# Attention heads divided in channel layout, moved by transfers instead of TensorE transposes

### What is the reference?

```python
x = _L0_cond_ref(...)   # adapter: x + Wu'(relu(Wd' x + bd)) + bu, Wd', Wu' made from cond
x = _L1_cond_ref(...)   # x + down(quantised(value * gelu(gate))) of a conditioned RMS norm
x = _L2_cond_ref(...)   # layer norm, plus tanh(cond @ lin_w.T + lin_b), times weight, plus bias

def _attention(x, W_q, W_k, W_v, W_o):          # N_HEADS = 16, d_head = 16
    q, k, v = split(x @ W_q.T), split(x @ W_k.T), split(x @ W_v.T)
    attn = softmax(scale * einsum('bnqd,bnkd->bnqk', q, k), axis=-1)
    o = einsum('bnqk,bnkd->bnqd', attn, v)
    o = o.transpose(0, 2, 1, 3).reshape(b, l, dm)
    return o @ W_o.T
def _swiglu(x, gate_w, hidden_w, out_w, out_b):
    return silu(x @ gate_w.T) * (x @ hidden_w.T) @ out_w.T + out_b
x = x + (t @ attn_alpha_w.T) * _attention(_ada_rmsnorm(x, t, gamma, beta), W_q, W_k, W_v, W_o)
return x + (t @ ffn_alpha_w.T) * _swiglu(_ada_rmsnorm(x, t, gamma, beta), gate_w, hidden_w, out_w, out_b)
```

### What does the change do?

Both transposes of the heads are gone from PE (`head_transposes`, `out_transposes`). `heads_t` is instead moved by five transfers for each group of four heads: two for the sums of exponentials, three for the numerators, which land in channel layout. The values now stand in rows of (16 values, 16 ones, 16 values), so that a strip of the value product holds 16 rows of numerators and 16 equal rows of sums. VectorE takes reciprocals of the sums: for the first eight heads of 4096 sums laid out as 128 x 32, which go through DRAM and come back spread over 16 rows each; for the last eight of the spread sums, in four pieces. One multiplication for each half of the channels divides, and GpSimd takes over the low part of the first half. The copy of V from one buffer to the other on VectorE (`move_v`) is gone, as there are two V buffers. Projections, norms and entry transposes of the bodies move by some steps. The Q and K stacks are stored in the layout in which they are read, with three copies, and are loaded by 2 transfers for a group of heads instead of 12. In the body NB more filler matmuls run (`keep_busy` 20 and 12 for 16), one quarter of an output product moves from step 5 to step 7, and the last attention body has three fillers of five matmuls. In the first body the order of transfers changes, the last centring comes one step earlier, and the conditioning of the last batch comes after the splitting of the weights. `first_half`, `probs` and small tiles are laid out anew for this. The diff is cut to its core.

```diff
-        k.qk_scratch = nc.dram_tensor("qk_scratch", (NB, 2, 2, 2, P, L), F32,
+        k.qk_scratch = nc.dram_tensor("qk_scratch", (NB, 2, 2, 3, DH, NH // 2, L), F32,
                                       kind="Internal").ap()
         k.alpha_rows = nc.dram_tensor("alpha_rows", (NB, 2 * D), F32, kind="Internal").ap()
+        k.sums_scratch = nc.dram_tensor("sums_scratch", (NB, 2, NH // 2, L), F32,
+                                        kind="Internal").ap()
...
+    k.v = [sb(f"v_{n}", [P, TT, NH // 2, 3, DH], F32) for n in ("even", "odd")]
...
+    alpha_of = lambda b: alpha if b < LAST else probs[:, 0, 0, :].rearrange("p (a d) -> p a d", a=2)
...
+    ENTRY_T = lambda b: (2, 3) if b == 0 else (1, 2) if b == 1 else (0, 1)
+    MODULATE = lambda b: (2, 3) if b == 0 else (2, 2) if b == 1 else (1, 1)
+    ROUND = lambda b: 5 if b == 0 else 3 if b == 1 else 2
+    QK = lambda b: (7, 8, 9, 10) if b == 0 else (5, 6, 9, 10) if b == 1 else (4, 5, 8, 9)
+    V = lambda b: (11, 12) if b < 2 else (10, 11)
+    SPLIT_O = lambda b: (4, 6) if b == 1 else (4, 5)
+    WO = lambda b: (7, 8) if b == 1 else (6, 7)
+    OUT_1 = lambda b: (0, 1, 2, 7) if b == NB else (0, 1, 2, 3)
+    NORM_C = lambda b: (10, 12) if b == NB else (10, 11)
+    EXIT_T = lambda b: (11, 14) if b == NB else (11, 12)
     WO_BANK = lambda b, i: S[:, i, :] if b == LAST else M[i]
-    ENTRY_T, QK, V = (2, 3), (7, 8, 9, 10), (11, 12)
-    OUT_T, WO = lambda b: 2 if b == NB else 4, lambda b: (3, 4) if b == NB else (5, 6)
-    EXIT_T = (11, 12)
-    ENTRY_FILL, OUT_FILL = (M[0], T), (T, M[0])
+    INVERT = lambda b: (3, 4, 4, 5) if b == 1 else (2, 3, 3, 4)
+    INVERT_ROWS = lambda b: 26 if b == 0 else 20
+    TIMES = lambda b: (None if b == 0 else 23, 6 if b == 1 else 5)
+    ENTRY_FILL = (T, M[0])
...
-    DOWN_2, SCALES_3, QUANT_3, QT_3, DOWN_3, CENTRE = 1, 7, (9, 11), 15, 19, (6, 23)
+    DOWN_2, SCALES_3, QUANT_3, QT_3, DOWN_3, CENTRE = 1, 7, (9, 11), 15, 19, (6, 22)
...
-                dst = scratch[b:b + 1] if isinstance(b, int) else scratch[bass.ds(b, 1)]
-                sp.dma_start(dst[:, n // 2, n % 2].rearrange("o h q t -> q (o h) t"),
-                             split[:, n % 2].rearrange("q (h t) -> q h t", h=2))\
-                  .then_inc(qk_out[n % 2], DMA)
+                which, a = divmod(n, 2)
+                dst, own = scratch[b, a, which], split[:, a]
+                both = dst[0:3:1 + which][0:2]
+                sp.dma_start(both.rearrange("s r p t -> (r p) s t"),
+                             own.rearrange("q (s t) -> q s t", s=2)).then_inc(qk_out[a], DMA)
+                sp.dma_start(dst[2 - which].rearrange("r p t -> (r p) t"), own[:, 0:L])\
+                  .then_inc(qk_out[a], DMA)
             def load_stacks(b, g):
                 if g == 0:
                     for slot in range(2):
-                        sp.wait_ge(qk_out[slot], (b + 1) * 2 * DMA)
+                        sp.wait_ge(qk_out[slot], (b + 1) * 4 * DMA)
                 if b == 0:
                     sp.wait_ge(ones_ready, g + 1)
                 wait(sp, st_mm, (b - 1) * STEPS + 8 * g + 8)
-                src = scratch[b:b + 1] if isinstance(b, int) else scratch[bass.ds(b, 1)]
-                for which, dst, parts in ((0, stack_q[g], (0, 0, 1)), (1, stack_k[g], (0, 1, 0))):
-                    for a in range(2):
-                        for i, hl in enumerate(parts):
-                            r = 64 * a + DH * i
-                            rows = src[:, which, a, hl, 32 * g:32 * g + 32, :]
-                            sp.dma_start(dst[r:r + DH, :, :].bitcast(F32),
-                                         rows.rearrange("o (p r) t -> r (o p) t", r=DH))\
-                              .then_inc(stack_in[g], DMA)
+                for a in range(2):
+                    src = scratch[b, a][:, :, :, 2 * g:2 * g + 2, :]
+                    sp.dma_start(k.stack[g][64 * a:64 * a + 3 * DH, :, :, :].bitcast(F32)
+                                 .rearrange("p w j t -> p w (j t)"),
+                                 src.rearrange("w s r j t -> (s r) w (j t)"))\
+                      .then_inc(stack_in[g], DMA)
...
+            def move_heads(b, g):
+                c, r = g // 2, 64 * (g % 2)
+                sp.wait_ge(ht_ready, b * 4 + g + 1)
+                if c and b:
+                    sp.wait_ge(heads_ready, b * 2 + 1)
+                for i, own in enumerate((DH, 5 * DH)):
+                    if c == 0:
+                        sp.dma_start(k.sums_scratch[b, 0, 4 * g + 2 * i:4 * g + 2 * i + 2, :],
+                                     heads_t[own:own + 2 * DH:DH, :]).then_inc(sums_in, DMA)
+                    else:
+                        sp.dma_start(sums[r + 2 * i * DH:r + 2 * (i + 1) * DH, :],
+                                     heads_t[own:own + 2 * DH, :]).then_inc(sums_in, DMA)
+                wait(sp, o_lo[c], b)
+                for to, own, n in ((0, 0, DH), (DH, 3 * DH, 2 * DH), (3 * DH, 7 * DH, DH)):
+                    sp.dma_start(numerators[r + to:r + to + n, c, :],
+                                 heads_t[own:own + n, :]).then_inc(heads_in, DMA)
+            def gather_sums(b):
+                sp.wait_ge(sums_in, (b * 4 + 2) * 2 * DMA)
+                sp.dma_start(head_sums[:, :], k.sums_scratch[b, 0].rearrange("h (x y) -> (h x) y", y=32))\
+                  .then_inc(rows_moved, DMA)
+            def store_inverse(b):
+                sp.wait_ge(inv_ready, b * 5 + 1)
+                sp.dma_start(k.sums_scratch[b, 1].rearrange("h (x y) -> (h x) y", y=32), head_sums[:, :])\
+                  .then_inc(rows_moved, DMA)
+            def spread_inverse(b):
+                sp.wait_ge(rows_moved, (b * 3 + 2) * DMA)
+                wait(sp, heads_ready, b * 2)
+                sp.dma_start(first_inverse(b), k.sums_scratch[b, 1].unsqueeze(1)
+                             .to_broadcast([NH // 2, DH, L])).then_inc(rows_moved, DMA)
...
+                early = sum(step < 8 for step in QK(b))
                 if entry:
-                    for n in range(4):
+                    for n in range(early):
+                        store_qk(b + 1, n)
+                if attend:
+                    move_heads(b, 0)
+                if entry:
+                    for n in range(early, 4):
                         store_qk(b + 1, n)
                 if b == 0:
+                    store_max(b, 2)
                     load_ffn(4)
                     load_ffn(5)
                     sp.dma_start(out_bias[:, :], k.rows[:, R_OUTB, :]).then_inc(params_in, DMA)
-                if attend:
+                elif attend:
                     store_max(b, 2)
                 if entry:
                     load_stacks(b + 1, 0)
+                if attend:
+                    move_heads(b, 1)
+                if b == 0:
+                    store_max(b, 3)
+                if entry:
                     load_stacks(b + 1, 1)
                 if attend:
-                    store_max(b, 3)
+                    gather_sums(b)
+                    store_inverse(b)
+                    if b:
+                        store_max(b, 3)
+                    spread_inverse(b)
                 if entry:
                     load_stacks(b + 1, 2)
+                if b == 0:
+                    store_max(1, 0)
+                if attend:
+                    move_heads(b, 2)
                 if leave:
                     store_out(b - 1, 0)
-                if entry:
+                if entry and b:
                     store_max(b + 1, 0)
...
+                    h, n = 4 * g + j, b * STEPS + 8 * g + 2 * t + j // 2
+                    own = v[b % 2][:, t, h // 2, h % 2:h % 2 + 2, :]
+                    last = pe.matmul(PV[32 * j:32 * j + 32, :], own.rearrange("p a c -> p (a c)"),
+                                     probs[:, n % 3, j % 2, :], start=t == 0, stop=t == TT - 1)
...
-            def head_transposes(b, g):
-                pe.wait_ge(ht_ready, b * 4 + g + 1)
-                claim("T", heads_ready, b * 4 + g + 1)
-                for t in range(TT):
-                    last = pe.transpose(T[:, t * P:(t + 1) * P], heads_t[:, t * P:(t + 1) * P],
-                                        k.ident[:, :])
-                last.then_inc(heads_mm, 1)
-            def out_transposes(b, c):
-                pe.wait_ge(heads_ready, b * 4 + 4)
-                claim(("T", 0)[c], o_lo, b * 2 + c + 1)
-                transposes(OUT_FILL[c], heads, c, o_mm)
             def project_o(b, i):
-                pe.wait_ge(o_hi, b * 2 + 2)
-                pe.wait_ge(o_lo, b * 2 + 2)
+                half = i if b == LAST else 0
+                pe.wait_ge(o_hi, b * 2 + 2 + half)
+                pe.wait_ge(o_lo[0], b + 1)
+                pe.wait_ge(o_lo[1], b + 1 + half)
...
+                    pe.matmul(M[1][:, 0:D], W[0][:, G_QKVO, 0:P], W[0][:, G_QKVO, 0:D],
...
-                    if i == 1 and (leave if g == 0 else attend):
```

(153 more changed lines are left out.)

188 lines of the change are left out of this document (96 added, 92 removed).

### Where does the old version spend its time?

The page is one execution under the profiler, slowest core; times in us unless marked ns, Lnnn a source line. Parts: engine busy times, 40 slices in busy tenths (PEclk is TensorE's granted clock), DMA queues, the critical chain, the costliest instruction groups (busy, mean ns, idle before and its releaser), DMA issues.

```text
span 1129.8 us, 18705 instructions
## 1 busy us (share of the span) xinstructions
PE 1064.7 (94%) x6978; PEld 726.8 (64%) x6978; DVE 717.6 (64%) x1071; ACT 625.3 (55%) x979; POOL 375.0 (33%) x312
## 2 busy tenths in 40 slices
PE   5779999999998889999999999999999999989988
PEld 2137887787865435666666666566666666646778
DVE  1257877676477787666666756766666675665252
ACT  0126776766666666555646645555564664555431
POOL 0024466455430742313212412331321241223233
PEclk9979999999999999999999999999999999999999
DMA  9991111101311532211311221121131122100000
GB/s 337 411 279 61 38 39 38 38 19 39 94 52 43 171 85 72 83 39 48 119 51 39 86 74 53 67 80 39 48 121 49 39 86 75 54 14 2 19 11 19
DMA packets 50137, 88.36 MB, mean 78 GB/s; under 512 B 9144, under 2 KB 21432, under 8 KB 47808
## 3 DMA queue, kind: packets, MB, share of 16 engines
q1 hardware_dynamic: 45568, 82.97, 22.4%
q10 hardware_dynamic: 4480, 4.20, 1.5%
HBM read 63.79 MB, written 23.09 MB: 77 GB/s over the span
## 4 chain that ended last, share of the span: by engine, by line
PE 65%; issue 3%; DVE 3%; ACT 3%; POOL 1%; POOLq 0%; ACTq 0%; DVEq 0%
PE fill_pair L81 13%; PE bank L1316 11%; PE fill_pair L82 10%; PE fill_pair L83 10%; PE score_pair L1304 8%; PE score_pair L1285 5%; PE bank L1324 2%; ACT probs L1572 1%; PE score_pair L81 1%; PE score_pair L83 1%; PE score_pair L82 1%; DVE maxes L1717 1%; DVE act_t_lo L1743 1%; PE bank L1347 1%; PE bank L419 1%
## 5 line engine op out<-in xcount | busy, mean ns | idle before, releaser
L1717 DVE TENSOR_REDUCE maxes<-score_pair 128x2 f32<-128x1024 f32 x238 | 291.5, 1225 | 194.7 <-PE score_pair L1285 193.8
L1572 ACT ACTIVATE probs<-score_pair 128x1024 f32<-128x1024 f32 x250 | 255.3, 1022 | 200.5 <-PE score_pair L1304 200.4
L1888 POOL TENSOR_TENSOR hid_lo<-full_c,hid_hi 128x512 fp32r<-128x512 f32 x64 | 83.3, 1301 | 267.0 <-ACT hid_hi L1595 267.0
L81 PE MATMUL fill_pair<-act_t_hi,wt_hi 128*128 128x256 f32 x512 | 156.8, 306 | 2.4 <-DVE act_t_hi L1694 2.4
L82 PE MATMUL fill_pair<-act_t_lo,wt_hi 128*128 128x256 f32 x512 | 145.2, 284 | 0.0
L83 PE MATMUL fill_pair<-act_t_hi,wt_lo 128*128 128x256 f32 x512 | 144.9, 283 | 0.0
L1316 PE MATMUL bank<-probs,v 128*32 128x512 f32 x1024 | 137.3, 608 | 0.3 <-ACT probs L1572 0.2
L81 PEld LDWEIGHTS fill_pair<-act_t_hi,wt_hi 128*128 128x128 f32 x512 | 98.0, 191 | 60.7 <-issue 57.2
L1304 PE MATMUL score_pair<-stack_q,stack_k 49*128 49x512 f32 x500 | 124.4, 494 | 6.4 <-ACT probs L1572 6.2
L81 PE MATMUL score_pair<-up_hi,h_hi 128*128 128x512 f32 x256 | 104.6, 409 | 1.3 <-POOL h_lo L893 1.3
L83 PE MATMUL score_pair<-up_hi,h_lo 128*128 128x512 f32 x256 | 100.3, 392 | 0.0
(11 more groups left out here) (196 smaller groups left out, 2022.5 us busy)
## 6 DMA issues: line engine op xcount, KB each, us to landing
qk_scratch<-split SPq DMA_DIRECT2D x32, 512.0 KB, 2.8
stack_q<-qk_scratch SPq DMA_DIRECT2D x192, 64.0 KB, 2.2
stack_k<-qk_scratch SPq DMA_DIRECT2D x192, 64.0 KB, 2.2
stage<-wdd_t SPq DMA_DIRECT2D x8, 1024.0 KB, 9.0
stage<-wdu_t SPq DMA_DIRECT2D x8, 1024.0 KB, 11.6
xt<-x_t SPq DMA_DIRECT2D x8, 512.0 KB, 3.9
xres<-x SPq DMA_DIRECT2D x8, 512.0 KB, 5.7
wt_raw<-pieces SPq DMA_DIRECT2D x8, 512.0 KB, 4.5
```

The source lines that it names most:

```text
L81: pe.matmul(out, left[0], right[0], start=start, stop=False)
L1572: act.activation(probs[:, t % 2, 2 * jj:2 * jj + 2, :], pair[:, :, :], ACT.Exp, scale=DH ** -0.5).then_inc(exp_ready, 1)
L1717: dve.tensor_reduce(out[:, :, 4 * jj + t], pair[:, :, :], axis=AX.X, op=ALU.max).then_inc(max_ready, 1)
L1888: pool.tensor_tensor(out, value, hi, ALU.subtract)\
```

### How long did it take before?

| what | before |
|---|---|
| time, median of 3 runs | 1132.87 us (1132.84 to 1132.98) |
| the profiled execution | 1131.66 us |
| its span | 1129.8 us |
| PE busy | 1064.7 us, 94% |
| DVE busy | 717.6 us, 64% |
| ACT busy | 625.3 us, 55% |
| POOL busy | 375.0 us, 33% |
| granted TensorE clock, mean | 0.99 of full speed |

### What was expected?

PE was taken as the bound where the change acts: 1132.9 - 19.7 (transposes) + 3 (end) + 1 (transfer waits) - 1 (first body's order) = 1116, taken as 1115 us as late fillers may hide more; range 1106 to 1125 us.

### Faster or slower?

Change in run time: +0.53%.

| what | before | after |
|---|---|---|
| time, median of 16 runs | 1133.01 us | 1139.24 us |
| ratio of the times | | 1.0053, 95% interval 1.0044 to 1.0062 |
| the profiled execution | 1131.66 us | 1140.10 us |
| its span | 1129.8 us | 1138.3 us |
| PE busy | 1064.7 us | 1063.0 us |

The first fence holds lines of the page after (the span, the busy times, and the granted clock in 40 slices), and last the clock's line of the page before.

The account below looks back on a forecast made before the run.

Parts of the forecast that it names:

- TensorE is the limit where the change acts: Where the change acts, PE is busy 99.27 of 100 us (500 to 600 us), so work leaving it should leave the time.
- The prediction priced the first body's new order: In the first body, the new order was put at a gain of 1 us.
- One transpose is 0.10 us, 192 of them are 19.7 us: Head transposes and transposes back leaving PE: 192 at about 0.10 us each, 19.7 us off the time.
- Work added to VectorE is hidden: Where the change acts, DVE is busy 66.25 of 100 us, so work added to it should be hidden.
- The end costs 3 us net: In body NB, transfers and reciprocals add 4 to 6 us of chain, partly covered; 3 us net charged.
- a better held clock: At the end, PE was idle 4.85 of 40 us at clock 0.96; holding it better gives 1 to 2 us back.
- the in-order queue holds up maxima and stacks in each of eight bodies: Head moves in the one queue make PE wait some 3 us in each of eight bodies: 1138 us; slower had chance 0.06.

### Why was the prediction wrong?

The prediction was 1115 us, faster with a chance of 0.91; measured were 1139.24 us against 1133.01 us, slower by 0.53%.

**The main cause.** The change slows the first of the transformer's nine bodies, in which batch 0 has its attention while the last of the MLP and the splitting of the weights still run. Its part of the trace went from 64.8 to 74.2 us, 9.4 us more, which by itself exceeds the 8.5 us by which the profiled span grew. TensorE isn't full there, and what it waits for came later than before. With dummy matmuls on TensorE in the second half of this body, the old order of VectorE and GpSimd, and a new order of its transfers, and nothing else changed, the kernel took 1134.87 us, 4.4 us less (ratio 1.0008 to the kernel before, where the change has 1.0053). The second cause is the division: with its 128-column reciprocals cut to 8 columns, which leaves most sums uninverted, and nothing else changed, the kernel took 1134.99 us, 4.3 us less. With both sets of edits it took 1127.56 us, 0.44% faster than the kernel before.

**"TensorE is the limit where the change acts": right for the middle only.** A stretch of the middle was read, 99.27 of 100 us busy, and taken for the whole transformer. In a middle body it held. In the first body TensorE was busy for only 56.69 of 64.80 us before the change, and 12 of the 192 transposes stood there. Putting twelve transposes that nobody reads back there cost nothing that shows: that body took 73.2 us and the kernel 1140.21 us, with an interval that overlaps the change's. The prediction priced the first body's new order at 1 us of gain, and it lost 9.4. This step failed by some 10 us.

**"One transpose is 0.10 us, 192 of them are 19.7 us": the price right, the count on the path wrong.** A middle body lost 24 transposes and 2.30 us of TensorE's busy time, which is 0.096 us for each. But 0.80 us came back as idle time, so such a body gained 1.5 us, and the bodies 2 to 6 together took 461.6 us for 470.6, 9.0 us less. Body 1 gained nothing (91.9 to 92.1 us): TensorE was busy for 1.9 us less, but waited 3.2 us for ScalarE's exponentials, VectorE's maxima and a low part, where these had cost it 1.4 us. Nor did the first body, the last attention body or the end gain. So 9.0 us of the forecast 19.7 were there.

**"Work added to VectorE is hidden": wrong in the last attention body.** Its steps 2 to 7 have no projections of a next batch in them, and the division is waited for. From 994.13 to 1001.82 us VectorE was busy for 7.68 of 7.69 us; a part of that stretch in its timeline after the change, and then the three waits of TensorE around it:

```profile
995.28 1.75 DVE L1821 RECIPROCAL sums<-sums 128x128 f32<-128x128 f32 x2
996.95 1.16 DVE L1803 TENSOR_REDUCE maxes<-score_pair 128x2 f32<-128x1024 f32 x1
998.03 0.67 DVE L1853 TENSOR_TENSOR xn_c<-fill_pair,alpha 128x512 f32<-128x512 f32 x1
998.62 0.94 DVE L1821 RECIPROCAL sums<-sums 128x128 f32<-128x128 f32 x1
999.48 1.16 DVE L1803 TENSOR_REDUCE maxes<-score_pair 128x2 f32<-128x1024 f32 x1
```

```profile
998.16 0.50 PE L1381 MATMUL score_pair<-stack 48*128 48x512 f32 x2 [0.36 <-DVE maxes L1803]
1000.69 0.49 PE L1381 MATMUL score_pair<-stack 48*128 48x512 f32 x2 [1.26 <-DVE maxes L1803]
1003.47 0.55 PE L79 MATMUL fill_pair<-wt_hi,act_t_hi 128*128 128x256 f32 x1 [1.28 <-DVE act_t_lo L1837]
```

The maxima and the divided heads both came late, TensorE stood idle three times (0.36, 1.26 and 1.28 us) and ran at half clock for 6.8 us from 1002.2 us: 83.6 us for 80.1. With short reciprocals it was 79.9 us, without half clock. The change also puts three groups of five dummy matmuls into this body, 2.57 us of TensorE's work (0.86, 0.86 and 0.85); they were there with the short reciprocals too, and what they cost by themselves wasn't measured.

**"The end costs 3 us net": right in size, in part by luck.** It took 2.6 us more. TensorE waited 2.15 us for the low part of the divided heads and 3.38 us later on, and the fillers didn't hide it. But the 1 to 2 us that a better held clock was to give back did not come: the clock of this stretch was 0.96 before and 0.97 after, with 3.4 us at half clock in both.

**The rival, "the in-order queue holds up maxima and stacks in each of eight bodies": its time near, its place wrong.** It was given 3 us in every body and 1138 us. That this lies near the measured 1139.24 us is luck: the middle bodies show no such wait, and of the stored maxima TensorE waited for one in the whole first body, for 1.18 us. There the queue did stand for 9.7 us behind the sums that VectorE had yet to invert, and held up the load of a stack. When the order of VectorE and GpSimd was put back, so that its centring operations no longer met GpSimd's, TensorE waited 4.85 us for the stored maxima of the next batch, which had been issued right behind such a load. When load and maxima were issued ahead of the inverted sums, the wait moved to the single buffer of finished heads, 2.88 us on ScalarE, and the kernel took 1140.23 us. Each of the orders tried pays another wait.

**What set the half clock.** The clearest cause is TensorE's stall behind the slow centring operations of the last layer norm (4.36 us for four, beside GpSimd's). All five traces with the change's order of VectorE have this stall, 2.5 to 3.4 us long, and half clock from within it or right behind it, for 6.8 to 27.3 us. All four traces with the old order have neither there; in them the clock falls only later, in a wait for the stored maxima or at the copy of the finished heads. The spell ahead of it, which begins at 394.6 us in the changed kernel, is less clear. A wait of 1.41 us ends 1.8 us before it, but the kernel before has the same wait (1.42 us) and keeps its clock. Its length was 13.7, 6.8 and 0 us in three kernels that are alike up to there, and 3.4 us with twelve transposes put back, so what these did for it isn't shown; in all four traces with fillers it was gone. What isn't settled is how the 9.4 us divide, as each edit uncovered the next wait, and single edits differ from the change by little more than their intervals. The page "TensorE: Matmul & The Clock Gate" of the Trainium skill has, in its section "What's actually happening", the same two levels of the clock, 1.2 and 2.4 GHz; the traces show the two levels as 0.50 and 1.00.

### What carries over to other kernels?

Read the limit of every stage that a repeated edit touches, the first and the last round above all: what is dead weight for a full TensorE may be free where it waits for others, and its waits there can cost it its clock as well. When work leaves TensorE for VectorE and a transfer queue, look for the round that has nothing else to do while it waits, and for what stands behind the new transfer in the same queue. A single buffer that transfers read is a wait for whoever fills it.

### What did the runs show of the hardware?

- A reciprocal is dear by its columns: 128 x 128 took 0.93 us and 128 x 32 0.35 us on average, and 128 x 8 0.19 us (median), so (0.93 - 0.35) / 96 = 6.0 ns a column, where a maximum over 1024 columns took 1.22 us, 1.2 ns a column. The page "VectorE: DVE Perf Modes" of the Trainium skill, in the section "First, the fixed hardware budget", has the reciprocal as an iterative divide with a repeat count of 8; a column that costs 5 times that of a maximum agrees with repeated work, though not with 8 times.
- A VectorE operation of 0.41 us took up to 2.52 us beside GpSimd's 1024-column operations, ending 0.15 us behind one of them (416.74 and 416.59 us).
- The transfers of 384 KB into the stacks took 6.3 us from issue to landing (median), where those of 64 KB took 2.2 us before; 4 KB of maxima issued behind two of them were waited for until 7.7 us after their issue (418.22 to 425.88 us, with the old order of VectorE put back).
- Of 16 executions of the changed kernel the times spread from 1135.3 to 1143.1 us and the mean clock from 0.976 to 0.989, while the kernel before spread from 1132.1 to 1135.7 us. The two executions with the highest clock (0.989 and 0.988) were the two shortest (1135.3 and 1136.4 us). Two kernels that are alike up to the first half-clock spell of the changed one had none, or one of 6.8 us for 13.7, in their traces.
